# Decoder layer with a graph attention and experts: graph units of two layers issued as one run of 16, attention one batch ahead with its score maxima in a part of their own, aggregation transposed

## The diff under test

- The loop over batches and layers becomes a loop over five phases p = 0 to 4. A phase is `prepare(p)` and then `steps(p)`. The steps run the units of layer 1 of batch p - 1 and of layer 0 of batch p as one run of 16 (8 in phases 0 and 4), without a break between the two layers.
- `prepare(p)` has all 24 score tiles and maxima of the attention of batch p + 1, the output and normalisation of the attention of batch p, the linear parts and features of both layers, and some of the W1 splits. The transposed scores, exponentials and values of batch p + 1 lie between the units, two tiles a step (three in phase 0). Routing of a batch comes a phase later.
- A unit's order changes (`unit(q)`: pairs of heads and tiles of rows in another order). The aggregation is taken for four heads and two units at a time, with the features as the stationary side (128 x 32) and the transposed probabilities moving (128 x 128), into four column groups; its output is transposed, so that layer 0 needs no transposition before layer 1, bias is a scalar of each partition, and layer 1 is turned back by `turn_z`.
- The division by the sums moves ahead of the transposition: DVE takes the reciprocal of each unit's sums (`reciprocal`), and GpSimd multiplies the probabilities by it (`scale_p`), 2 operations of 128 x 256 for a unit.
- `Mt`, `feat`, `snT` are doubled, `PTg` has four parts, and the attention's `orv`, `attnT`, `wo` move to another area.

The diff, cut to its core (of the functions taken out, shown above, only the heads are left):

```diff
...
-W1_STEPS = dict(zip([(0, 0, 1), (0, 0, 3), (0, 0, 5), (1, 0, 2), (1, 0, 6), (2, 0, 2), (2, 0, 6), (3, 0, 0)], range(E)))
-W2_STEPS = {(B - 1, L, q): 3 * L + (q - 3) // 2 for L in range(2) for q in (3, 5, 7)}
...
-AHEAD = 2
-PTU = 10
+W1_S = {0: ((3, 0), (6, 1)), 1: ((3, 4), (6, 5)), 2: ((3, 6), (6, 7))}
+W1_U = {(0, 4): 2, (0, 7): 3}
+W2_U = {(3, 5): 0, (3, 8): 1, (3, 11): 2, (3, 14): 3, (4, 2): 4, (4, 5): 5}
...
+def phase_units(p):
+
+    return [(2 * p - 1, q) for q in range(8) if p >= 1] + [(2 * p, q) for q in range(8) if p < B]
+
+
+def slot_steps(p):
+
+    first, per = (1, 3) if p == 0 else (3, 2)
+    steps, values = {}, {}
+    if p + 1 < B:
+        for j in range(HKV * SLOTS):
+            steps.setdefault(first + j // per, []).append((j // SLOTS, j % SLOTS))
+        for g in range(HKV):
+            values[first + (SLOTS * g + SLOTS - 1) // per + 1] = g
+    return steps, values
...
+        orv = carve([P, S])
+        attnT = carve([P, 2, S])
+        wo = carve([P, 2, D])
         carve = carver(work[:, :])
         es = carve([P, 2, 2, S])
         Pm = carve([P, 2, 2, S])
-        PTg = carve([P, 2, 2, 2, P])
-        Mt = carve([P, 2, S])
-        feat = carve([P, 2, D])
-        z = carve([P, 2, D])
-        zm = carve([P, D])
-        ze = carve([P, D])
+        PTg = carve([P, 2, 2, 2, 2, P])
+        Mt = carve([P, 2, 2, S])
+        feat = carve([P, 2, 2, D])
+        zT = carve([P, 2, S])
+        zm = carve([P, S])
+        ze = carve([P, S])
+        zb = carve([P, S])
...
-        orv = carve([P, S])
-        attnT = carve([P, 2, S])
-        wo = carve([P, 2, D])
...
+
+        def unit(q):
+
+            return q // 4, (q // 2) % 2, 2 * (q // 4) + q % 2
 
...
+            def scale_p(n):
+
+                pool.wait_ge(recip_ready, n + 1)
+                for i in range(2):
+                    ins = nc.gpsimd.tensor_scalar(Pm[:, n % 2, i, :], Pm[:, n % 2, i, :], grv[:, n % 2, i:i + 1], None, ALU.mult)
+                ins.then_inc(p_scaled, 1)
+
+            for p in range(B + 1):
+                if 1 <= p < B:
+                    inverse_root(norm_x1(p), 2, 0)
+                if p + 2 < B:
+                    windows(p + 2)
+                for k, (gl, q) in enumerate(phase_units(p)):
+                    if k == 14:
+                        inverse_root(norm_x2(p - 1), 2, 2)
+                    scale_p(8 * gl + q)
+                if p == B:
+                    inverse_root(norm_x2(p - 1), 2, 2)
+                if p >= 2:
+                    scatter(p - 2)
             scatter(B - 1)
...
             def gexp(gl, q):
                 n = gl * 8 + q
-                it, hp = q // 4, q % 4
                 act.wait_ge(masked, n + 1)
                 if n >= 2:
-                    m = n - 2
-                    act.wait_ge(pt_full, (m // 8) * PTU + 2 + m % 8 + 1)
+                    act.wait_ge(recip_ready, n - 1)
+                    act.wait_ge(pt_full, n - 1)
                 for i in range(2):
                     ins = nc.scalar.activation(Pm[:, q % 2, i, :], es[:, q % 2, i, :], ACT.Exp,
                                                bias=nmx[:, q % 2, i:i + 1],
-                                               accum_out=psums[:, it, 2 * hp + i:2 * hp + i + 1])
+                                               accum_out=psums[:, q % 2, i:i + 1])
...
+                act.wait_ge(pt_full, n + 1)
+                if n >= 4:
+                    act.wait_ge(agg_done, n // 2 - 1)
+                nc.scalar.activation(PTg[:, (q // 2) % 2, q % 2].rearrange("p h j i -> p (h j i)"), ps[:, pb_bank("p", n), :], ACT.Copy
+                                     ).then_inc(pt_copied, 1)
...
+            def prepare(p):
+                if p >= 1:
+                    elu_exp(2 * p - 2, 1)
+                if p < B:
+                    copy_feat(2 * p)
+                if p >= 1:
+                    copy_feat(2 * p - 1)
+                for _, e in W1_S.get(p, ()):
+                    high_w1(e)
+                if p == 2:
+                    copy_x2(0)
+                    route_exp(0)
+                if p + 1 < B:
+                    copy_maxima(p + 1)
+
+            def steps(p):
+                un = phase_units(p)
+                n_un = len(un)
+                slots, _ = slot_steps(p)
+                slope(*un[0])
+                for k in range(n_un + 2):
+                    now = slots.get(k, [])
+                    if 1 <= k <= n_un:
+                        gexp(*un[k - 1])
+                    if k + 1 < n_un:
+                        slope(*un[k + 1])
+                    for g, u in now[:-1]:
+                        exps(p + 1, g, [u])
+                    if k >= 2:
+                        pt_copy(*un[k - 2])
+                    for g, u in now[-1:]:
+                        exps(p + 1, g, [u])
+                    if k in (8, 16):
+                        elu_exp(un[k - 1][0], 0)
+                    if k == 12:
+                        elu_exp(2 * p - 1, 1)
+                    if (p, k) in W1_U:
+                        high_w1(W1_U[p, k])
+                    if (p, k) in W2_U:
+                        high_w2(W2_U[p, k])
+                    if p >= 3 and k == 1:
+                        copy_x2(p - 2)
+                    if p >= 3 and k == 2:
+                        route_exp(p - 2)
+
...
+            def elu_exp(gl, g):
+                act.wait_ge(zneg, 2 * gl + g + 1)
                 nc.scalar.activation(ze[:, :], zm[:, :], ACT.Exp).then_inc(zexp, 1)
...
 
-                link(nc.vector.tensor_scalar(Mt[:, :, :], x1[:, b % 2], -1.0, 1.0, ALU.mult, ALU.add))
-                link(nc.vector.tensor_scalar(Mt[:, :, :], Mt[:, :, :], MASK_VAL, None, ALU.mult))
+                link(nc.vector.tensor_scalar(Mt[:, b % 2], x1[:, b % 2], -1.0, 1.0, ALU.mult, ALU.add))
...
+                dve.wait_ge(z_turned, b + 1)
+                nc.vector.tensor_tensor(res[:, 1], ps[:, pb_bank("z", b), :].rearrange("p (a d) -> p a d", a=2), x1[:, b % 2], ALU.add
+                                        ).then_inc(z_read, 1)
+                dve.wait_ge(z_read, b + 1)
                 norm_in(res[:, 1], 2)
 
...
-                        out=es[:, q % 2, i, :], in0=es[:, q % 2, i, :], in1=Mt[:, it, :], scale=1.0,
+                        out=es[:, q % 2, i, :], in0=es[:, q % 2, i, :], in1=Mt[:, gl // 2 % 2, it, :], scale=1.0,
...
-            def elu_in(b, L, it):
...
-                dve.wait_ge(agg_done, 8 * gl + 4 * it + 4)
-                link(nc.vector.reciprocal(grv[:, :], psums[:, it, :]))
-                nc.vector.tensor_tensor(z[:, it, :].rearrange("p (h o) -> p h o", h=GH),
-                                        ps[:, MB, 0:D].rearrange("p (h o) -> p h o", h=GH),
-                                        bc(grv[:, :], 2, GO), ALU.mult).then_inc(misc_free, 1)
-                dve.wait_ge(misc_free, use("agg", b, L, it) + 1)
-                link(nc.vector.tensor_tensor(z[:, it, :], z[:, it, :], bvec[:, L, :], ALU.add))
-                nc.vector.tensor_scalar(zm[:, :], z[:, it, :], 0.0, None, ALU.min).then_inc(zneg, 1)
-
-            def elu_out(gl, it):
-                dve.wait_ge(zexp, 2 * gl + it + 1)
-                nc.vector.scalar_tensor_tensor(out=z[:, it, :], in0=ze[:, :], scalar=-1.0, in1=z[:, it, :],
+            def reciprocal(gl, q):
+                n = gl * 8 + q
+                dve.wait_ge(p_ready, n + 1)
+                wait(dve, p_scaled, n - 1)
+                nc.vector.reciprocal(grv[:, q % 2, :], psums[:, q % 2, :]).then_inc(recip_ready, 1)
+
+            def elu_in(gl, g):
+                dve.wait_ge(agg_done, 4 * gl + 2 * g + 2)
+                wait(dve, h_ready, 2 * gl + g)
+                nc.vector.tensor_scalar(zb[:, :], ps[:, MB, S * g:S * g + S], bT[:, gl % 2, g:g + 1], None, ALU.add
+                                        ).then_inc(z_drained, 1)
+                dve.wait_ge(z_drained, 2 * gl + g + 1)
+                nc.vector.tensor_scalar(zm[:, :], zb[:, :], 0.0, None, ALU.min).then_inc(zneg, 1)
+
+            def elu_out(gl, g):
+                dve.wait_ge(zexp, 2 * gl + g + 1)
+                nc.vector.scalar_tensor_tensor(out=(h1T, zT)[gl % 2][:, g, :], in0=ze[:, :], scalar=-1.0, in1=zb[:, :],
...
+            def prepare(p):
+                low = dict(W1_S.get(p, ()))
+
+                def scores_max(g):
+                    if p + 1 < B:
+                        maxima(p + 1, g)
+                    if g in low:
+                        low_w1(low[g])
+
+                if p >= 1:
+                    elu_in(2 * p - 2, 1)
+                scores_max(0)
+                if p >= 1:
+                    elu_out(2 * p - 2, 1)
+                if p < B:
+                    attn_out(p)
+                    sn_parts(2 * p)
+                scores_max(1)
+                if p < B:
+                    attn_norm(p)
+                    sn_turned(2 * p)
+                if p >= 1:
+                    sn_parts(2 * p - 1)
```

(264 more changed lines are left out.)

260 lines of the change are left out of this document (65 added, 195 removed).

## What the kernel has to compute

```python
def gat_layer(x, adj, W, a_self, a_neigh, b):
    feat = jnp.einsum('nf,hfo->hno', x, W)
    attn_self = jnp.einsum('hno,ho->hn', feat, a_self)
    attn_neigh = jnp.einsum('hno,ho->hn', feat, a_neigh)
    e = attn_self[:, :, None] + attn_neigh[:, None, :]
    e = jax.nn.leaky_relu(e, LRELU_ALPHA)
    e = e + MASK_VAL * (1.0 - adj)[None, :, :]
    alpha = jax.nn.softmax(e, axis=-1)
    out = jnp.einsum('hnm,hmo->hno', alpha, feat) + b[:, None, :]
    out = jnp.transpose(out, (1, 0, 2)).reshape(out.shape[1], -1)
    return jax.nn.elu(out)
...
x = _layernorm(x + attention(x))                       # causal softmax, then @ Wo
x = _layernorm(x + gat_layer(gat_layer(ctx, x, ...0), x, ...1))
x = _layernorm(x + experts(x))                         # top 2 of 8, gelu, weighted sum
```

## Where the time went without the edit

| what | value |
|---|---|
| time, median of 3 runs | 706.62 us (704.65 to 707.14) |
| the profiled execution: its own time / span | 703.96 us / 702.1 us |
| PE busy | 515.9 us (73%) |
| PE weight loads busy | 382.2 us (54%) |
| DVE busy | 422.0 us (60%) |
| ACT busy | 327.1 us (47%) |
| POOL (GpSimd) busy | 73.7 us (10%) |
| chain that ended last | PE 46%, DVE 25%, issue 10%, ACT 9%, DMA 6% |
| mean granted TensorE clock | 0.801 of full speed |

### Profiler output for the unedited kernel

The page is one execution under the profiler, slowest core; times in us unless marked ns, Lnnn a source line. Parts: engine busy times, 40 slices in busy tenths (PEclk is TensorE's granted clock), DMA queues, the critical chain, the costliest instruction groups (busy, mean ns, idle before and its releaser), DMA issues.

```text
span 702.1 us, 13218 instructions
## 1 busy us (share of the span) xinstructions
PE 515.9 (73%) x4417; PEld 382.2 (54%) x4418; DVE 422.0 (60%) x1144; ACT 327.1 (47%) x788; POOL 73.7 (10%) x131
## 2 busy tenths in 40 slices
PE   6555857679976679986768996885711999999940
PEld 4322435465654565664555574764610788888830
DVE  4859148834379943459862549836664556555527
ACT  1303416426725435735423855737502656666610
POOL 6000010000000020000020001030021022222212
PEclk9877998859979858978767995558555999999985
DMA  8323311300010032000002007300045476666514
GB/s 245 92 66 73 119 59 61 120 3 1 10 50 2 1 100 83 2 1 0 1 28 66 1 1 239 121 31 0 1 136 197 172 256 238 239 232 226 215 55 148
DMA packets 34827, 64.82 MB, mean 92 GB/s; under 512 B 4676, under 2 KB 27284, under 8 KB 31444
## 3 DMA queue, kind: packets, MB, share of 16 engines
q1 hardware_dynamic: 31528, 57.96, 24.7%
q0 software_dynamic: 1872, 5.13, 2.1%
q10 hardware_dynamic: 1380, 1.12, 0.5%
HBM read 30.75 MB, written 9.20 MB: 57 GB/s over the span
## 4 chain that ended last, share of the span: by engine, by line
PE 46%; DVE 25%; issue 10%; ACT 9%; DMA 6%; SPq 2%; POOL 1%; ACTq 1%; POOLq 0%; DVEq 0%
PE ps L1523 8%; PE ps L1399 6%; PE ps L1306 6%; DVE w L870 5%; PE ps L1536 5%; DVE work L960 3%; DVE work L955 3%; PE ps L1387 3%; ACT work L675 2%; PE ps L1538 2%; PE ps L1351 2%; PE ps L1324 2%; DMA KS<-k_parts 1%; PE ps L1284 1%; ACT w L697 1%
## 5 line engine op out<-in xcount | busy, mean ns | idle before, releaser
L1399 PE MATMUL ps<-work 128*128 128x32 f32 x512 | 86.9, 323 | 11.9 <-DVE work L970 8.2
L1399 PEld LDWEIGHTS ps<-work 128*128 128x128 f32 x512 | 85.6, 252 | 18.5 <-issue 12.5
L675 ACT ACTIVATE work<-work,nmx 128x256 f32<-128x256 f32 x128 | 63.6, 500 | 32.3 <-DVE nmx L964 32.3
L788 ACT ACTIVATE work<-ps,b1T 128x128 f32<-128x128 f32 x184 | 52.1, 365 | 44.1 <-PE ps L1523 43.4
L870 DVE TENSOR_REDUCE w<-ps 128x2 f32<-128x512 f32 (+1 forms) x96 | 63.2, 686 | 14.8 <-PE ps L1241 8.3
L646 ACT ACTIVATE w<-ps 128x512 f32<-128x512 f32 x96 | 54.5, 599 | 31.6 <-PE ps L1286 20.9
L955 DVE TENSOR_TENSOR work<-ps,work 128x512 f32<-128x512 f32 x64 | 43.9, 686 | 39.1 <-ACT work L664 38.8
L1536 PE MATMUL ps<-w,work 128*128 x184 | 61.1, 379 | 1.5 <-DVE work L1146 1.5
L1146 DVE TENSOR_TENSOR work<-work 128x512 f16<-128x512 f32 x46 | 31.7, 692 | 45.5 <-ACT work L793 45.5
L1306 PE MATMUL ps<-w 128*32 128x128 f32 (+1 forms) x1024 | 49.7, 335 | 3.9 <-DVE work L885 3.2
L1246 PE MATMUL ps<-ident_b,maskS 128*128 128x256 bf16 x64 | 20.5, 320 | 43.5 <-DVE w L870 43.0
(11 more groups left out here) (197 smaller groups left out, 987.5 us busy)
## 6 DMA issues: line engine op xcount, KB each, us to landing
w<-in_w SPq DMA_DIRECT2D x14, 1024.0 KB, 7.2
KS<-w SPq DMA_DIRECT2D x12, 1024.0 KB
work<-w SPq DMA_DIRECT2D x11, 1024.0 KB, 4.6
work<-x_rows SPq DMA_DIRECT2D x23, 129.0 KB, 2.1
work<-in_w SPq DMA_DIRECT2D x2, 1024.0 KB, 7.3
w<-y_rows SPq DMA_DIRECT2D x8, 256.0 KB, 4.7
q_parts<-w SPq DMA_DIRECT2D x8, 192.0 KB, 2.8
w<-q_parts SPq DMA_DIRECT2D x8, 192.0 KB
```

Source lines behind the costliest of these rows:

```text
L675: ins = nc.scalar.activation(Pm[:, q % 2, i, :], es[:, q % 2, i, :], ACT.Exp, bias=nmx[:, q % 2, i:i + 1], accum_out=psums[:, it, 2 * hp + ...
L788: ins = nc.scalar.activation(hid[:, P * f:P * f + P], ps[:, 2 + 2 * par + half, P * (f % 4):P * (f % 4) + P], ACT.Gelu_apprx_tanh, bias=b1 ...
L1399: ins = nc.tensor.matmul(ps[:, MB, GO * h:GO * h + GO], PTg[:, q % 2, i, jt, :], feat[:, jt, GO * h:GO * h + GO], start=(jt == 0), stop=(j ...
```

## On the chip

The kernel now needs 0.56% more time.

The changed kernel takes 709.56 us (median, 706.22 to 715.43) where the kernel before took 705.78 us beside it: ratio 1.0056, 95% interval [1.0034, 1.0079]. It is slower by half a per cent, where 674 us had been forecast.

The account below looks back on a forecast made before the run. PE was no longer the limit: DVE set the preparation (33 us), ACT the units (60), so 93 for 108 a middle batch. Start 97 plus 78, 186, 112 and 5 gave 478 against 511, 33 less: 674 us, range 652 to 697.

Parts of the forecast that it names:

- the 33 that had been forecast: Whole graph part before routing: it ends at 478 us where routing began at 511, 33 us less.
- The price of one scaling operation: GpSimd's new scaling, 128 operations of 128x256: about 0.35 us each, estimated from a cast of 2048 elements taking 1.88 us.
- the way to the other side: Far dearer GpSimd scaling: 4.8 us a unit in place of 4.0, 64 units add 51 us, 725 us; slower 0.06.
- The mechanism: Graph units: GpSimd's scaling lies in the two-deep chain exponential, reciprocal, scaling, transposition, so a far dearer scaling lengthens units.
- The sum without that term: Up to routing: start 97, plus 78, 186, 112 and 5 for the last elu, is 478 us.
- 2 x 93 = 186 us: Two middle batches: 33 us preparation (DVE) and 60 us units (ACT) each, 93 for 108, 30 saved in all.
- Phase 0 was put at 78 us: First batch of the graph part: it keeps its length, near 78 us.
- 67 + 45: Last two runs, 16 and 8 units with the W2 splits: about 67 and 45 us.
- The transposed aggregation: Graph units: takes off PE part of 20.5 us a batch; PE no longer the limit, so nothing more counted.
- The separate part for the score maxima: Junction between unit runs: the 24 maxima, 16.5 us of DVE, move there, within a 33 us preparation; 16 units run unbroken.

## Review

### Why the prediction was wrong

The main cause: the changed kernel multiplies each unit's probabilities by the reciprocal of their sums on GpSimd, 2 x 0.968 us a unit, between the exponential and the transposition, and PE, ACT and DVE stand in their queues behind what waits for it. That costs 39 us: with the multiplication left out the kernel took 670.6 us, with it 709.6. The rest of the change gains 37 us (707.6 us for the kernel before, timed beside it, less 670.6), a little more than the 33 that had been forecast.

- **The price of one scaling operation** was the term that failed. It was put at 0.35 us, from a cast of 2048 elements a partition that took 1.88 us. Measured: 0.968 us for 256 elements on 128 partitions. The prediction had named this as the way to the other side, at 4.8 us a unit and 725 us, and gave "slower" 6%. It came out at 4.6 us a unit (295.4 us for 64) and 709.6 us. Nothing in the profile before had this operation at this width. The cast's 1.88 us are 0.23 us for 256 elements by proportion, and the nearest row of the same kind, a scaling of 2 elements a partition, took 0.25 us (L533, its row stands below this list). Even their sum, 0.48 us, is half of what was measured: a different operation said nothing of what each further element costs. An unpriced operation in a chain of waits deserved a far larger chance.
- **The mechanism** named with it, a chain two units deep (exponential, reciprocal, scaling, transposition), was right. What keeps it at two units the prediction didn't say. The two buffers of probabilities alone are not it: with a third buffer the kernel took 713.4 us. The issue order holds it as well. At each step ACT copies the transposed probabilities of unit k - 2 before it takes the exponential of unit k, and PE transposes unit k - 2 ahead of the scores of unit k + 2; both stand behind the scaling of unit k - 2. With the third buffer and that transposition and copy (and the aggregation and elu steps behind them) one step later the kernel took 678.7 us, with the full scaling on GpSimd, and PE's wait for it fell from 64.4 to 9.5 us. Whether the later issue would gain anything with two buffers was not run. By the code it can't set the exponential free, which then still waits for the transposition of two units before.
- **The sum without that term** held, in part by balance. Preparation and 16 units of the two middle batches were put at 2 x 93 = 186 us, and without the scaling came to 184.0 (204.6 with it). Of each 93, 33 were for the preparation, which took 34.4 and 39.2 us, and 60 for the units, which took 54.8 and 55.7. Phase 0 was put at 78 us and came to 75.4 without the scaling (82.1 with it); the last two phases were put at 67 + 45 and came to 69.1 + 48.2 (80.8 + 52.9). The forecast of 674 us had 0.7 us a unit of scaling in it; the kernel with none of it took 670.6, and with one of a unit's two multiplications, 0.97 us, 681.1.
- **Where the loss lies.** It is in all phases, not only where the units have no attention beside them: 4, 10, 10, 12 and 4 us of the five. Beside attention work most units follow each other at 3.1 us with the scaling and without. The loss comes where the run falters. In phase 1, from slope to slope on ACT, the fourth step takes 4.0 us and the two with an elu 5.2 and 5.0, without the scaling 2.2 and 3.4 and 3.4; and from the slope of the last unit to the end of the stretch it is 16.8 us against 12.5. At the elu steps DVE's queue stands as well: it waits for the aggregation ahead of `elu_in` (L1040) and for ACT's exponential ahead of `elu_out` (L1047), 47.7 us in all in the changed kernel (rows below) and 24.0 in the one without the scaling.
- **The transposed aggregation** was counted as nothing, since PE would no longer set the pace. With its instructions issued twice and the scaling left out the kernel took 664.2 us against 670.6, so the instructions as such cost nothing. But the granted clock rose with them and PE's busy time in the graph part stayed the same (277.2 and 275.8 us), so whether the 60 us of PE that the transposed form saves (86.9 to 26.3) are slack isn't shown.
- **The separate part for the score maxima** isn't the loss: with the maxima of two batches put back between the units, and the scaling as it is, the kernel took 710.2 us.

The row of the scaling of 2 elements in the kernel before, and DVE's waits at the elu steps in the changed kernel from 100 to 520 us (line waited for, us in total, times, longest):

```profile
L533 POOL TENSOR_SCALAR vare<-mv 128x2 f32<-128x2 f32 x12 | 3.0, 248 | 352.2 <-DVE mv L894 352.2
```

```profile
DVE work L1047 <- ACT work L816: 30.6, 13, 5.6
DVE work L1040 <- PE ps L1502: 17.1, 7, 4.4
```

The other engine as such costs little: with the multiplication on DVE, 2 x 0.350 us a unit, the kernel took 683.0 us, and with one of the two on GpSimd (the other left out), 0.97 us a unit, 681.1. What counts is how long the step lasts. The Trainium skill, "GPSIMD Engine Reference", section "Elementwise — side-by-side cycle accounting", has VectorE 1.96 times as fast for an addition of two tiles. This case's traces agree in direction and show more: 968 against 350 ns, 2.8 times, for one tile and a scalar for each partition. The Trainium skill, "PSUM — Partial Sum Buffer", section "Engine vs sequencer instructions", says that the queues of ScalarE, VectorE and GpSimd are strict FIFO and that matmuls start in program order; the trace agrees, since at 435.7 us in the changed kernel PE had waited 2.67 us ahead of a transposition with the scores of a later unit behind it.

Open: how the 37 us that the change gains without the scaling divide between the run of 16, the attention further ahead and the transposed aggregation's shorter path; no kernel undid one of these alone, without the scaling. Open too are the 8 us between the kernel with the third buffer and the later issue (678.7) and the one without the scaling (670.6).

### What to carry to other kernels

- Price a new operation from a row of the same operation, engine and width. If there is none, and the operation lies in a chain of waits, give the bad price a real chance, and work out at which price it starts to hurt: here 0.97 us a unit cost 10 us, and the next 0.97 us cost 28.
- When a stage with a longer flight enters a software pipeline, count how many units the issue order of each queue leaves in flight. Here a further buffer alone did nothing (713.4 us), since the consumer's instruction still stood in a queue ahead of the producer of the next unit; moving it one step later on top of the buffer gave 35 us.
- Where no engine is over 60% busy, as in the last stretch of units here (DVE 59%), look first for what waits in a queue. Taking the multiplication off the chain gave 4 us of its 42, though GpSimd had been busy in only 35% of it.

### What the runs showed of the hardware

- GpSimd's multiplication of 256 f32 elements a partition by a scalar of each partition took 0.968 us, and 2 elements 0.242 us: about (968 - 242) / 254 = 2.9 ns an element, an estimate from these two widths. The 128 operations varied: median 0.922 us, longest 1.357. DVE took 0.350 us for the 256.
- With GpSimd busy 27% of the span in place of 11%, DVE's operations were hardly longer in the mean: the masked maximum took 427 ns with the scaling and 422 without, the score maxima 687 and 686. What one operation loses while GpSimd works beside it was not read.
- Twice the aggregation instructions made PE's time for them 39.9 us in place of 25.0, not 50, and the mean granted clock of the profiled execution was 0.836 in place of 0.810. From 97.5 to 476 us PE was busy 275.8 us in place of 277.2. Groups of the two kernels, both without the scaling:

```profile
L1493 PE MATMUL ps<-work 128*32 128x128 f32 x512 | 25.0, 323 | 4.5 <-ACT work L735 3.3 <-DVE work L1031 1.2
```

```profile
L1493 PE MATMUL ps<-work 128*32 128x128 f32 x1024 | 39.9, 304 | 5.5 <-ACT work L735 3.8 <-DVE work L1031 1.2
```
